# Layer 0's routed feed-forward: order of stores and loads, a turned router, the shared part added early, and the output in parts

## The edit

- All row stores of `l0f` go ahead of all expert loads. Batches 6 and 7 have row buffers of their own (in `xn`, which later holds the ranking's scratch), so their normalisation waits for no store; the first table operation in that scratch waits for the stores instead.
- The router's weights stand in TensorE (8 columns) and 400 tokens move: 24 products of 400 columns in two halves, then a copy and 8 small transposes, for 96 products of 8 columns. The router comes earlier among the shared products. A sum on VectorE stands for eight small products of the ranks.
- At the stage's end the shared part is added to the residual by itself. VectorE adds the two rows of each token, and 32 transposes bring the sums back, for 64 products with the identity.
- The output of tokens 512 to 799 is stored when `l3f` begins; the rest follows in 4 parts, each after its addition. `l3f`'s later loads wait for the first gather.

```diff
 def normalise(self, act, b):
-        if b >= self.ring:
+        if b >= self.ring and self.last_rows is None:
             act.wait_ge(c.sem("ln_back"), self.backs_before + b - self.ring + 1)
-            if self.written:
-                act.wait_ge(c.sem(self.written), 16 * (self.ring + 1))
...
 # RoutedFfn.sync
-        for b in range(4):
+        for b in range(B):
             self.write_rows(c, sp, b)
-        for e in range(4):
-            self.load_expert(c, sp, e)
-        for b in range(4, B):
-            self.write_rows(c, sp, b)
-        for e in range(4, self.ROUTED - 1):
+        for e in range(self.ROUTED - 1):
             self.load_expert(c, sp, e)
...
+    def pe_router(self, c, pe, h):
+        a, b = self.halves[h]
+        pe.wait_ge(self.s("router_split"), 2)
+        for k in range(KD):
+            mm = product(pe, [c.psum[0:self.ROUTED, 1, 0:HALF]], self.router_hi[:, k, :], self.router_lo[:, k, :],
+                         [(c.xn_hi[:, k, a:b], c.xn_lo[:, k, a:b])], k == 0, k == KD - 1)
+        mm.then_inc(self.s("logits_units"), 1)
...
 # RoutedFfn.pe_shared_down
-            product(pe, [c.psum[:, self.LAST_BANKS[u], 0:HALF]], self.dn_hi[:, j, w], self.dn_lo[:, j, w],
-                    [(self.h_hi[:, k, a:b], self.h_lo[:, k, a:b])], k == 0, False)
+            mm = product(pe, [c.psum[:, self.LAST_BANKS[u], 0:HALF]], self.dn_hi[:, j, w], self.dn_lo[:, j, w],
+                    [(self.h_hi[:, k, a:b], self.h_lo[:, k, a:b])], k == 0, k == 1)
+        mm.then_inc(self.s("dn_units"), 1)
...
 # RoutedFfn.pe_sum
+        pe.wait_ge(self.s("added"), u + 1)
         for b in range(4):
-            for k in range(2):
-                mm = pe.matmul(c.psum[:, self.LAST_BANKS[u], b * S:(b + 1) * S],
-                               self.sum[:, k, 4 * h + b, m * P:(m + 1) * P], c.identity[0:S, 0:S], start=False,
-                               stop=b == 3 and k == 1)
+            pe.wait_ge(self.s("sums"), 2 * h + b // 2 + 1)
+            mm = pe.transpose(c.psum[:, self.LAST_BANKS[u], b * S:(b + 1) * S],
+                              self.sum[:, 0, 4 * h + b, m * P:(m + 1) * P], c.identity[0:S, 0:S])
...
 # RoutedFfn.pe
-        for j in range(2):
-            self.pe_shared(c, pe, 0, j)
-            self.norm.back(pe, 2 * j + 4)
-            self.norm.back(pe, 2 * j + 5)
-        pe.wait_ge(self.s("router_split"), 2)
+        self.pe_shared(c, pe, 0, 0)
+        self.norm.back(pe, 4)
+        self.norm.back(pe, 5)
+        self.pe_router(c, pe, 0)
+        self.pe_shared(c, pe, 0, 1)
+        self.norm.back(pe, 6)
+        self.norm.back(pe, 7)
+        wait_for_input(c, pe, self)
+        pe.wait_ge(self.s("logits_moved"), 1)
+        self.pe_router(c, pe, 1)
+        self.pe_shared(c, pe, 0, 2)
+        pe.wait_ge(self.s("logits_moved"), 2)
         for b in range(B):
-            t = slice(b * S, (b + 1) * S)
-            wait_for_input(c, pe, self, b + 1)
-            for k in range(KD):
-                mm = product(pe, [c.psum[0:S, 1, b * self.ROUTED:(b + 1) * self.ROUTED]], c.xn_hi[:, k, t],
-                             c.xn_lo[:, k, t], [(self.router_hi[:, k, :], self.router_lo[:, k, :])],
-                             k == 0, k == KD - 1)
+            mm = pe.transpose(c.psum[0:S, 3, b * self.ROUTED:(b + 1) * self.ROUTED],
+                              self.logits_turned[:, b * S:(b + 1) * S], c.identity[0:self.ROUTED, 0:self.ROUTED])
         mm.then_inc(self.s("logits"), 1)
-        self.pe_shared(c, pe, 0, 2)
         self.pe_shared(c, pe, 0, 3)
+        self.pe_shared(c, pe, 1, 0)
         self.pe_ranks(c, pe)
...
 # RoutedFfn.dve_places
         n, t, parts = g * k, self.TILES, self.s("table_parts")
+        dve.wait_ge(self.s("rows_written"), 16 * (B + 1))
...
 # RoutedFfn.dve
+        def sums(h):
+            dve.wait_ge(self.s(f"sum_landed{h}"), 32)
+            for x in range(2):
+                first, second = (self.sum[:, k, 4 * h + 2 * x:4 * h + 2 * x + 2, :] for k in range(2))
+                dve.tensor_tensor(first, first, second, ALU.add).then_inc(self.s("sums"), 1)
+        for u in range(2 * KD):
+            add(u, u)
+        sums(0)
+        for u in range(KD):
+            add(u, 2 * KD + u)
+            if u == 0:
+                sums(1)
+        for u in range(KD, 2 * KD):
+            add(u, 2 * KD + u)
...
 # ChosenFfn.sync
+        sp.dma_start(c.out[:, :, self.tokens:T], c.residual[:, :, self.tokens:T]).then_inc(c.sem("out_written"), 16)
+        sp.wait_ge(self.s("x_landed0"), 16)
         for t in range(2, self.TILES):
...
 # program, after the last stage
-            sp.wait_ge(c.sem("residual_ready"), len(stages) + 1)
-            sp.dma_start(out, c.residual[:, :, :]).then_inc(c.sem("out_written"), 16)
-            sp.wait_ge(c.sem("out_written"), 16)
+            done = stages[-1].tokens
+            for m in range(KD):
+                sp.wait_ge(c.sem(stages[-1].name + "_added"), m + 1)
+                sp.dma_start(out[:, m, 0:done], c.residual[:, m, 0:done]).then_inc(c.sem("out_written"), 16)
+            sp.wait_ge(c.sem("out_written"), 16 * (KD + 1))
```

More of the change, by code:

```diff
@@ L125, in __init__ @@
         self.backs_before, self.splits_before = backs_before * B, splits_before * B
-        self.rows, self.ring, self.split, self.written = None, 6, True, None
+        self.rows, self.ring, self.split, self.last_rows = None, 6, True, None
     def bank(self, b):
@@ L131, in row @@
     def row(self, b):
+        if b >= self.ring and self.last_rows is not None:
+            return self.last_rows[0:S, b - self.ring, :]
         return self.rows[0:S, b % self.ring, :]
@@ L721, in buffers @@
             c.sb(own, n + "_" + x, [S, B, e]) for x in ("logits", "sigmoid", "rank", "member", "tile", "lane"))
+        self.totals = c.sb(own, n + "_totals", [S, e])
         self.chosen = c.sb(own, n + "_chosen", [S, B, k, e])
@@ L745, in buffers @@
         square = B * e * e
-        self.above, self.equal = (spare[0:S, i * square:(i + 1) * square].rearrange(
+        self.last_rows = spare[:, 0:2 * D].rearrange("p (r d) -> p r d", r=2)
+        self.above, self.equal = (spare[0:S, 2 * D + i * square:2 * D + (i + 1) * square].rearrange(
             "s (b x y) -> s b x y", b=B, x=e) for i in range(2))
+        self.logits_turned = spare[0:e, 2 * D + 2 * square:2 * D + 2 * square + T]
         self.lane_hits = spare[0:S, 0:B * k * P].rearrange("s (n l) -> s n l", n=B * k)
@@ L824, in pool @@
                 self.s("gu_split"), 1)
-            if j == 1:
+            if j == 0:
                 pool.wait_ge(self.s("router_split"), 1)
@@ L852, in pe_ranks @@
             pe.matmul(bank[:, x * e:g * e], c.ones[0:S, 0:S], member[:, 0:(g - x) * e], start=False, stop=x == g - 1)
[L853 to L856, removed]
+        pe.wait_ge(self.s("ranks"), 2)
+        pe.matmul(bank[:, g * e:(g + 1) * e], c.ones[0:S, 0:S], self.totals[:, :], start=True, stop=True).then_inc(
+            self.s("ranks"), 1)
     def pe_tables(self, c, pe):
@@ L935, in pe @@
         wait_for_input(c, pe, self, 4)
-        for j in range(2):
-            self.pe_shared(c, pe, 0, j)
-            self.norm.back(pe, 2 * j + 4)
-            self.norm.back(pe, 2 * j + 5)
-        pe.wait_ge(self.s("router_split"), 2)
-        for b in range(B):
-            t = slice(b * S, (b + 1) * S)
-            wait_for_input(c, pe, self, b + 1)
-            for k in range(KD):
-                mm = product(pe, [c.psum[0:S, 1, b * self.ROUTED:(b + 1) * self.ROUTED]], c.xn_hi[:, k, t],
-                             c.xn_lo[:, k, t], [(self.router_hi[:, k, :], self.router_lo[:, k, :])],
-                             k == 0, k == KD - 1)
+        self.pe_shared(c, pe, 0, 0)
[10 more added lines that the diff above has]
+        pe.wait_ge(self.s("logits_moved"), 2)
+        for b in range(B):
+            mm = pe.transpose(c.psum[0:S, 3, b * self.ROUTED:(b + 1) * self.ROUTED],
+                              self.logits_turned[:, b * S:(b + 1) * S], c.identity[0:self.ROUTED, 0:self.ROUTED])
         mm.then_inc(self.s("logits"), 1)
-        self.pe_shared(c, pe, 0, 2)
         self.pe_shared(c, pe, 0, 3)
+        self.pe_shared(c, pe, 1, 0)
         self.pe_ranks(c, pe)
         pe.wait_ge(self.s("logits_copied"), 1)
-        for j in range(4):
+        for j in range(1, 4):
             if j == 3:
@@ L978, in pe @@
         for u in range(2 * KD):
-            if u % KD == 0:
-                pe.wait_ge(self.s(f"sum_landed{u // KD}"), 32)
             if u == KD + 2:
-                pe.wait_ge(self.s("added"), KD)
+                pe.wait_ge(self.s("added"), 3 * KD)
                 half_turn(c.norms[self.index + 1], pe, 0)
@@ L993, in act @@
         high_gu(0)
-        high_gu(1)
         act.wait_ge(self.s("router_landed"), 16)
         act.activation(self.router_hi[:, :, :], self.router[:, :, :], ACT.Copy).then_inc(self.s("router_split"), 1)
+        high_gu(1)
         half_act(self.norm, act, 1, lambda: high_gu(2))
```

(28 more changed lines are left out.)

## The computation

```python
x = x + _L0_ffn_ref(_layernorm(x, axis=-1), router_w, gate_up_w, down_w, shared_gate_w, shared_up_w, shared_down_w)

def _L0_ffn_ref(hidden_states, ...):
    shared = silu(x @ shared_gate_w) * (x @ shared_up_w) @ shared_down_w
    logits = x @ router_w
    top_val, top_idx = top_k(logits, 2)
    probs = zeros_like(logits).at[arange(T)[:, None], top_idx].set(sigmoid(top_val))
    xin = probs.T[:, :, None] * x[None]
    gu = einsum('etd,edf->etf', xin, gate_up_w)
    gate, up = split(gu, 2, axis=-1)
    expert_out = einsum('eti,eid->etd', silu(gate) * up, down_w)
    return shared + expert_out.sum(axis=0)
```

## Baseline

| what | value |
|---|---|
| time, median of 3 runs | 2476.01 us (2470.41 to 2476.08) |
| the profiled execution: its time, its span | 2477.07 us, 2474.8 us |
| busy share of the span: TensorE, VectorE, ScalarE, GpSimd | 86%, 44%, 35%, 20% |
| mean granted TensorE clock (1 is full speed) | 0.918 |
| TensorE's idle time before the transposes of batches 6 and 7 (577.88 us) | 16.23 us |
| moved data, 40th part of the span from 557 to 619 us | 219 GB/s |
| granted clock and moved data, 762 to 768 us | 0.50, 228 GB/s |
| granted clock, 786 to 792 us | 0.94 |

### Its profile

One profiled execution on the slowest core, in us unless ns is written; L12 is line 12 of the kernel. 1 busy time (PEld: TensorE's weight loads), 2 busy tenths in 40 slices (PEclk: granted clock), 3 DMA queues, 4 the chain that ended last, 5 costly groups with the idle time before them and its releaser, 6 DMA issues.

```text
span 2474.8 us, 39280 instructions
## 1 busy us (share of the span) xinstructions
PE 2138.8 (86%) x14893; PEld 1727.2 (70%) x14893; DVE 1097.7 (44%) x2351; ACT 874.1 (35%) x1690; POOL 495.8 (20%) x358
## 2 busy tenths in 40 slices
PE   6989999887897899983667999889997999979996
PEld 5976666776447777771456777779996999955553
DVE  4447776553111265657642666532332455521111
ACT  3345656431221344433234555332214322222221
POOL 3233321310331221000012111023313111013232
PEclk7889999997997899985888999889998999989998
DMA  3210000226224110031001000012212000179995
GB/s 104 60 33 25 24 25 5 64 91 219 77 85 117 46 34 27 14 137 38 0 22 46 30 25 13 19 56 61 60 50 67 33 26 13 44 241 324 325 324 153
DMA packets 88746, 195.28 MB, mean 79 GB/s; under 512 B 9006, under 2 KB 13714, under 8 KB 87378
## 3 DMA queue, kind: packets, MB, share of 16 engines
q1 hardware_dynamic: 78450, 166.43, 20.7%
q0 software_dynamic: 10144, 26.75, 4.1%
HBM read 175.45 MB, written 19.53 MB: 79 GB/s over the span
## 4 chain that ended last, share of the span: by engine, by line
PE 65%; DVE 11%; DMA 10%; ACT 7%; issue 5%; POOL 1%; SPq 1%; ACTq 0%; DVEq 0%; POOLq 0%
PE psum L106 14%; PE psum L107 13%; PE psum L109 13%; DMA l3f_sum_dram<-l3f_y,l3f_rows 8%; PE psum L881 3%; PE psum L3266 2%; PE psum L2526 2%; PE psum L3236 2%; PE psum L2028 1%; PE psum L907 1%; PE psum L2219 1%; DVE l2x_highest L2110 1%; PE psum L3252 1%; PE psum L2736 1%; DVE ln_stats L143 1%
## 5 line engine op out<-in xcount | busy, mean ns | idle before, releaser
L1492 PE MATMUL psum<-l3f_gate_up,l3f_x_turned 128*128 128x352 f32 x496 | 154.2, 465 | 0.8 <-ACT l3f_x_turned L1551 0.8
L1492 PEld LDWEIGHTS psum<-l3f_gate_up,l3f_x_turned 128*128 128x128 f32 x496 | 93.0, 193 | 48.1 <-issue 1.7
L1762 POOL TENSOR_TENSOR l2x_ctx_lo<-l2x_ctx_raw,l2x_ctx_hi 128x1448 fp32r<-128x1448 f32 x8 | 26.3, 3288 | 402.3 <-ACT l2x_ctx_hi L1770 402.2
L3025 POOL TENSOR_TENSOR l0x_w_lo<-l0x_w_raw,l0x_w_hi 128x512 fp32r<-128x512 f32 x52 | 71.8, 1398 | 151.8 <-ACT l0x_w_hi L3278 127.4
L2069 ACT ACTIVATE l2x_probs<-psum,l2x_shift 100x361 f32<-100x361 f32 x128 | 64.9, 559 | 97.7 <-DVE l2x_shift L2114 96.2
L106 PE MATMUL psum<-xn_hi,l2f_w_gu_hi 128*128 128x400 f32 x256 | 90.7, 354 | 9.6 <-ACT l2f_silu L588 5.7
L3380 ACT ACTIVATE l0x_probs<-l0x_probs,l0x_lowest 100x361 f32<-100x361 f32 x128 | 75.1, 588 | 59.9 <-DVE l0x_lowest L3544 59.7
L107 PE MATMUL psum<-xn_lo,l2f_w_gu_hi 128*128 128x400 f32 x256 | 89.8, 351 | 0.0
L1518 PE MATMUL psum<-l3f_down,l3f_h_turned 128*128 128x512 f32 x186 | 85.1, 593 | 0.9 <-DVE l3f_h_turned L1583 0.9
L1467 POOL DMA_INDIRECT l3f_sum_dram<-l3f_y,l3f_rows x31 | 49.2, 1587 | 179.1 <-DMA l3f_sum_dram<-l3f_y,l3f_rows 144.2
L1577 DVE TENSOR_TENSOR l3f_h<-l3f_silu,psum 128x352 f32<-128x352 f32 x31 | 16.1, 521 | 153.9 <-ACT l3f_silu L1564 122.6
(11 more groups left out here) (522 smaller groups left out, 6253.4 us busy)
## 6 DMA issues: line engine op xcount, KB each, us to landing
l3f_gate_up<-in_slabs_dram SPq DMA_DIRECT2D x31, 1280.0 KB, 8.2
l3f_down<-in_slabs_dram SPq DMA_DIRECT2D x31, 512.0 KB
l0x_w_raw<-in_slabs_dram SPq DMA_DIRECT2D x52, 256.0 KB, 2.8
l0f_weights<-in_slabs_dram SPq DMA_DIRECT2D x8, 1536.0 KB
l1f_w_raw<-in_bit_w_dram SPq DMA_DIRECT2D x8, 1024.0 KB, 11.1
l2f_raw_gu<-in_slabs_dram SPq DMA_DIRECT2D x32, 256.0 KB, 2.7
l3f_down<-in_slabs_dram SPq DMA_DIRECT2D x31, 192.0 KB
l0x_ctx_raw<-in_ctx_dram SPq DMA_DIRECT2D x8, 724.0 KB, 4.2
```

The lines of the kernel that those rows point to most:

```text
L1492: mm = pe.matmul(c.psum[:, bank + x, 0:self.INNER], self.x_turned[:, t % 2, k, :], self.gate_up[:, q, at:at + self.INNER], start=k == 0, s ...
L3025: pool.tensor_tensor(self.w_lo[:, place, :], self.w_raw[:, n % 3, :], self.w_hi[:, place, :], ALU.subtract).then_inc(self.s("w_split"), 1)
```

## Expected

The prediction took the chain of waits through the token stores, queued behind four expert loads, and the stage end's 64 products as bounds. Gains of 19, 13, 3 and about 1 us: 2476 minus 36, so 2440 us, range 2428 to 2456.

## Timing with the edit

The kernel now needs 1.4% less time.

| | before | after |
|---|---|---|
| time, median of 4 runs | 2476.05 us (2470.41 to 2487.47) | 2443.01 us (2435.83 to 2443.93) |
| ratio, 95% interval | | 0.9855 (0.9815 to 0.9894) |
| the profiled execution: its time, its span | 2477.07 us, 2474.8 us | 2435.83 us, 2433.9 us |
| mean granted TensorE clock | 0.918 | 0.925 |

The change makes the kernel faster, by 33.0 us between the medians, inside the forecast range. The median of before now has a fourth execution in it, of 2487.47 us. The profiled execution of after is the fastest of its four, so its span differs by more, 40.9 us; where its other three lost 6.5 to 8.1 us is not known. The stages of the profiled pair show where the time went. A return load is one of the four transfers that bring the experts' rows back from DRAM at the stage's end.

What follows compares the result with a forecast made beforehand.

Steps and rivals of the forecast that it cites:

- the first term: Ahead of the routed feed-forward's expert loop: the loop starts at 605 us instead of 624, minus 19 us.
- the second: End of the routed feed-forward stage: it ends near 777 us instead of 790.9, minus 13 us.
- the own rows: Ahead of the router: with rows of their own, the last tokens can be normalised near 561 us instead of 577.05.
- The router: Ahead of the ranking: 24 wide products, some 5 us, replace 96 small ones of 16; ranking follows from about 573.
- The start of the loop: Expert loop of the routed feed-forward: starts at 605 us instead of 624, as expert loads meet the gather.
- The landing of the expert weights: Ahead of the expert loop: 12.6 MB from near 562 us at some 330 GB/s land near 601.
- The end of the stage: After the expert loop: 32 transposes, some 7 us, and VectorE additions, about 5, replace 64 products; minus 13 us.
- The output in parts: Program's end: some 3 us remain after the last addition instead of 5.7, minus 3 us.
- The last layer's loads behind the first gather: Layer 3's feed-forward: loads held back until the first gather give about minus 1 us.
- The feared way to slower: Expert weights land near 620 us at 220 GB/s, layer 3's held loads cost some 25: 2485 us; slower 0.03.

## Looking back

### Why the prediction was right, and which terms were off

The forecast was 2440 us in a range of 2428 to 2456, from three gains of 19, 13 and 3 us and one of 1 us in the last layer. The measured median is 2443.01 us, 33.0 us below before. The stages of the profiled pair give 24.0, 9.3 and 3.2 us: 36.5 us, near the forecast sum of 36. The mechanisms were right, but the first term had been put 5.0 us too small and the second 3.7 us too large. These two misses nearly cancel, so that the sum came out so close is partly luck. The 36.5 us are those of one profiled execution, the fastest of the changed kernel; the medians lie 33.0 us apart.

**Main cause.** Most of the gain comes from ahead of the expert loop, where the first tile is turned 24.0 us earlier. The largest part of that is one wait: the last 200 tokens were normalised at 577.05 us, after two row stores that had queued behind four expert loads of 1.5 MB; now they are normalised at 560.72 us. With the old order of stores and the old six row buffers both put back and the rest left as changed, the first tile came 14.5 us later and the stage took 226.55 instead of 210.22 us; three kernels with the same code ahead of the loop differ there by 0.9 us. The whole kernel took 2454.58 us (median of 4); its ratio to the kernel before is 0.9895 (0.9874 to 0.9916) against 0.9855 (0.9815 to 0.9894), intervals that overlap a little.

**The store order and the own row buffers for the last two batches are two cures for the same wait.** The prediction named the own rows and did not say that the order alone would do. With the order alone the last tokens were normalised 13.39 us into the stage, with own rows alone 13.26 us, with both 13.15 us, with neither 29.43 us. Own rows with the old order even turned the first tile 2.2 us earlier than both together, since the expert loads then start some 10 us sooner and the gather (the fetch of the first tile's rows) no longer meets them: it took 5.11 instead of 7.49 us.

**The router, forecast as 24 wide products of some 5 us for 96 small ones of 16 us.** Right for the kernel as it was: TensorE had idled 16 us, and the 96 products ran from 579 to 595 us at a granted clock of 0.50. The 24 wide ones take 4.3 us at the full clock, in two halves. But the two terms are not independent. With the old router alone put back the first tile came only 4.4 us later, where 9.6 of the 24.0 us had stayed with the old wait back. Two things make up most of the difference: nothing waited ahead of the small products, so a third of them ran 88 ns apart at the full clock and not 167; and the gather, 6.8 us later, met no expert loads and took 5.17 us instead of 7.49.

**The start of the loop, forecast at 605 us, came at 600.1.** The landing of the expert weights was forecast well, near 601 us (12.6 MB from 562 us on at 330 GB/s). The first tile waits for these weights as well as for the gather, so they had landed by 600.13 us. With the old six row buffers alone put back, with the old end of the stage, and with the next stage's loads held back, it was the weights that it waited for last; they landed 53.0 to 53.2 us into the stage, where the changed kernel turned its first tile at 52.56. The step that was mis-sized is what the meeting with the gather costs, 4 us put behind that landing. The gather did meet the loads and took 7.49 us instead of 5.12, but it ended at 599.99 us, along with the loads and not after them.

**The end of the stage, forecast as minus 13, gave 9.3 in the profiled pair,** and 6.9 to 9.3 us against the kernel before in the five kernels that have the new end and the next stage's loads as they are. The mechanism held: 64 products with the identity, 20.80 and 3.76 us of the old chain, gave way to 32 transposes. With the old end alone put back, those products were on the chain again (20.80 and 3.56 us) and the next stage began 41.4 us after the first of the loads that bring the experts' rows back was issued, against 31.7 to 34.1 us in those five. The step that failed is reading the transfer's end from the first half: the old chain showed a landing at 762.22 us, 12.3 us after the first issue, and the forecast took all rows to be there then. That was the first half. The second lands 22.5 us after the first issue and now ends last. The forecast had also put some 15 us of additions and transposes behind the landing; 9.2 us passed from the second landing to the next stage, so a part of the miss of 10 us is hidden by one of nearly 6 the other way.

Holding back the next stage's loads let the second half land after 20.6 us, in one run, against 22.5 to 24.6, so contention is 2 to 4 us of it; without those loads the transfer engines were busy for a share of 0.60 to 0.67 at 179 to 183 GB/s, where the next stage's loads reached a share of 0.93 at 313 GB/s. The Trainium skill, in "DMA: Bandwidth & Descriptors", section "Why a DMA increments its semaphore by 16 and not by 1", says that a transfer whose outermost dimension is 100 partitions is spread over 10 of the 16 engines. The measured share agrees, 10 of 16 being 0.625. That this spread is the cause of the pace was not shown: a transfer spread over 16 engines was not tried.

**The worth of this end for the whole kernel stays open.** With the old end put back the kernel took 2444.61 us against 2443.01, ratios 0.9886 (0.9867 to 0.9906) and 0.9855 (0.9815 to 0.9894); the intervals overlap, and the unchanged stages behind it took 1665.6 us in the one profile and 1673.7 in the other.

**The output in parts, forecast as minus 3, gave 3.2 us:** 2.43 us remain after the last addition instead of 5.66. All six experiments kept that part, and 2.41 to 2.52 us remained in each.

**The last layer's loads behind the first gather, forecast as minus 1,** cannot be told from the scatter: from an addition at the end of the stage ahead to the program's last one 292.3 us passed before and 291.7 after, and 289.2 to 292.9 us in the six kernels that undid or added other parts and have the same code there as the changed one.

**The feared way to slower did not occur.** It needed expert weights that land near 620 us and a last layer that loses 25 us. The weights had landed by 600.13 us, and the last layer took 291.7 us against 292.3.

### What to carry to other kernels

When a buffer ring makes a computation wait for a store, look at what stands ahead of that store in its queue: two 200 KB stores behind 6 MB of loads held up the first tile by 14.5 us here, and either more row buffers or another order removed the wait, so one of the two is enough. They are not equal: with the stores first the loads came some 10 us later, and the loop, which needs them, then started 2 to 3 us later than with the buffers alone. A chain of waits shows only the transfer that ended last against the old work; before making that work faster, look for when the other parts of the transfer land. Two gains that depend on one idle stretch do not add: the router and what was moved with it kept 9.6 us with the wait in place, and the router alone was worth 4.4 us without it.

### What the runs showed of the hardware that was not expected

**The granted clock fell while TensorE was busy.** In the changed kernel with the old router put back, the small products followed others that ran at the full clock. The engine ran these products of 8 columns, each with its own load of 100 columns of weights, one after another, and the clock went from 1.00 in the stretch from 560 to 564 us to a mean of 0.59 from 564 to 577 us, with 13.00 of 13.00 us counted busy and no wait; the distance of the products went from 88 to 167 ns. In the changed kernel, where 400 columns move past the same router weights, it stayed at 1.00 from 565 to 575 us, a stretch with 8.91 of 10.00 us busy. Why it fell was not tested further.

**A pause of TensorE comes and goes in unchanged code.** In the cross-attention behind the changed stage the chain of the kernel before has this step (start, duration, what):

```profile
941.72 1.18 PE psum L2219 x48
942.90 3.77 issue
946.67 0.43 PE psum L106
```

Such a pause of 3.6 to 4.8 us, in which nothing that the profile shows is waited for, stands there in six of the eight kernels profiled, and not in the changed kernel nor in the one with the old end of the stage. Each was profiled once, so whether the pause goes with the kernel or with the execution is open. Those two moved 95 packets on the instruction queue, the six others 104 or 105. The Trainium skill, in "Runtime: NRT & Kernel Launch", section "Instruction fetch mechanics", says that a taken branch to code that is not at hand makes the engine wait for its fetch. The pause stands where one turn of a loop ends and the next begins, and the packet counts point the same way; that it is this was not shown. Its 3.77 us are most of the 4.5 us by which the unchanged stages of the profiled pair differ. It is smaller than the 6.5 to 8.1 us by which the changed kernel's profiled run (2435.83 us) lies under its other three (2442.29 to 2443.93 us), and whether those have it is not known.
